# A gated complex recurrence ahead of a mixture of experts: merged four-chunk steps, a centred output norm, and statistics on ScalarE

**Trace summary.** One profiled execution on the slowest core, in us unless ns is written; L12 is line 12 of the kernel. 1 busy time (PEld: TensorE's weight loads), 2 busy tenths in 40 slices (PEclk: granted clock), 3 DMA queues, 4 the chain that ended last, 5 costly groups with the idle time before them and its releaser, 6 DMA issues.

```text
span 2992.5 us, 32067 instructions
## 1 busy us (share of the span) xinstructions
PE 2794.9 (93%) x11136; PEld 2071.5 (69%) x11136; DVE 1594.2 (53%) x2365; ACT 1232.0 (41%) x1858; POOL 306.1 (10%) x553
## 2 busy tenths in 40 slices
PE   5899889888989985999999999999999999999998
PEld 4455555555555543888888887888887888888887
DVE  4999999999999996423123223223123223223122
ACT  6666667676666652333133133133132233133122
POOL 0111111111111111001001001001001011001000
PEclk9999999999999997999999999999999999999999
DMA  3011112111111012310010010010010010010000
GB/s 121 15 42 43 44 54 70 43 42 43 42 42 42 28 57 80 104 47 12 28 47 15 25 49 10 29 46 11 29 46 12 29 46 11 29 46 11 28 15 15
DMA packets 57897, 115.79 MB, mean 39 GB/s; under 512 B 3946, under 2 KB 4080, under 8 KB 57492
## 3 DMA queue, kind: packets, MB, share of 16 engines
q1 hardware_dynamic: 57748, 113.96, 11.0%
HBM read 80.40 MB, written 33.55 MB: 38 GB/s over the span
## 4 chain that ended last, share of the span: by engine, by line
PE 59%; issue 0%; POOL 0%; ACT 0%; DVE 0%; POOLq 0%; DVEq 0%; ACTq 0%
PE psum L1151 12%; PE psum L1152 11%; PE psum L1153 11%; PE psum L1203 8%; PE psum L1205 8%; PE psum L1204 8%; PE psum L1145 1%; PE psum L1202 1%; POOL y_sc L1098 0%; POOL y_sc L1100 0%; DVE y_bn L1391 0%; DVE hid_lo L1374 0%; ACT psum L1313 0%; ACT psum L1274 0%; ACT hid_hi L1291 0%
## 5 line engine op out<-in xcount | busy, mean ns | idle before, releaser
L1374 DVE TENSOR_TENSOR hid_lo<-psum,hid_hi 128x512 fp32r<-128x512 f32 x256 | 177.1, 692 | 569.4 <-ACT hid_hi L1291 569.4
L470 PE MATMUL psum<-wout,h 128*128 128x512 f32 x1024 | 476.4, 620 | 0.0
L1367 DVE SCALAR_TENSOR_TENSOR psum<-psum,b_s,xn 128x512 f32<-128x512 f32 x128 | 97.1, 759 | 684.2 <-PE psum L1153 684.2
L1151 PE MATMUL psum<-xt_hi,sw_hi 128*128 128x512 f32 x1024 | 398.3, 389 | 0.0
L1152 PE MATMUL psum<-xt_lo,sw_hi 128*128 128x512 f32 x1024 | 398.3, 389 | 0.0
L1153 PE MATMUL psum<-xt_hi,sw_lo 128*128 128x512 f32 x1024 | 398.3, 389 | 0.0
L470 PEld LDWEIGHTS psum<-wout,h 128*128 128x128 f32 x1024 | 206.1, 201 | 242.3 <-issue 239.0
L1291 ACT ACTIVATE hid_hi<-psum 128x512 fp32r<-128x512 f32 x256 | 153.4, 599 | 372.0 <-DVE psum L1367 361.2
L453 PE MATMUL psum<-xt_hi,w_hi 128*128 128x512 f32 x512 | 233.0, 455 | 49.9 <-ACT xh L550 32.4
L1265 ACT ACTIVATE xn<-psum,b_s 128x512 f32<-128x512 f32 x128 | 88.3, 690 | 414.1 <-PE psum L1153 413.9
L1153 PEld LDWEIGHTS psum<-xt_hi,sw_lo 128*128 128x128 f32 x1024 | 192.2, 188 | 40.2
(11 more groups left out here) (147 smaller groups left out, 4791.1 us busy)
## 6 DMA issues: line engine op xcount, KB each, us to landing
rows<-in_x SPq DMA_DIRECT2D x32, 1024.0 KB, 5.4
stage<-in_w SPq DMA_DIRECT2D x72, 256.0 KB, 3.1
x_rows<-rows SPq DMA_DIRECT2D x16, 1024.0 KB, 4.3
rows<-x_rows SPq DMA_DIRECT2D x16, 1024.0 KB, 5.6
out_rows<-rows SPq DMA_DIRECT2D x16, 1024.0 KB, 4.2
stage<-in_sw SPq DMA_DIRECT2D x24, 256.0 KB, 3.5
h<-in_w_in SPq DMA_DIRECT2D x1, 2048.0 KB, 10.1
wout<-in_w_out SPq DMA_DIRECT2D x1, 2048.0 KB, 12.1
```

Source lines behind the costliest of these rows:

```text
L470: mm = pe.matmul(bank, h[:, k // KC, k % KC, j * P:(j + 1) * P], wout[:, k], start=False, stop=(k == HC - 1))
L1151: pe.matmul(bank, w_hi[:, kc, at], xt_hi[:, kc], start=(kc == 0), stop=False)
L1374: dve.tensor_tensor(hid_lo[:, k % 2], bank, hid_hi[:, k % 2].bitcast(F32), ALU.subtract).then_inc(hid_lo_done, 1)
```

**Old kernel.**

| what | value |
|---|---|
| time, median of 3 (lowest, highest) | 2993.7 us (2992.82, 2995.11) |
| profiled execution, its own time / its span | 2994.44 / 2992.5 us |
| busy, whole span: TensorE, VectorE, ScalarE, GpSimd | 93%, 53%, 41%, 10% |
| mean granted TensorE clock | 0.972 of full |
| ScalarE busy share by slice of a 40th, first sixteen | 6667676667666523 |
| VectorE busy share by slice, first sixteen | 4999999999999996 |

**Computes.**

```python
def attn(x):                      # linear recurrent unit, complex state of 512 channels
    xh = x @ w_in + b_in                                   # 512 -> 1024
    gate_x = sigmoid(block_diagonal(xh, w_gx, b_gx))       # 1024 -> 512, eight blocks
    gate_a = sigmoid(block_diagonal(xh, w_ga, b_ga))
    log_a = -8.0 * gate_a * softplus(a_real_param)
    a = exp(complex(log_a, a_imag_param * gate_a))
    xc = complex(xh[..., :512], xh[..., 512:])
    xc = sqrt(maximum(1 - exp(2 * log_a), 1e-6)) * gate_x * xc
    h = scan(h[s] = a[s] * h[s-1] + xc[s])                 # along the 2048 rows of a sequence
    return concatenate([h.real, h.imag], -1) @ w_out + b_out

x = x + layernorm(attn(layernorm(x)))
x = x + layernorm(ffn(layernorm(x)))      # a shared expert and two of eight routed ones
```

**Patch.**

- VectorE's elementwise steps (rounding, fractions, norms, gains, rotations) each cover all four chunks in one instruction, or two for the fractions and sums; GpSimd's chunk joins them. ScalarE's square roots, sines and cosines are merged likewise.
- `wout` and `b_out` have their row mean subtracted at the start, so that the output rows have mean zero. ScalarE squares them with a running sum (`y_squares`); VectorE scales and adds in one instruction (`y_add`).
- From tile 2 on ScalarE takes the statistics of the input rows (`x_statistics`): a sum, then a sum of squares.
- The transposes of tile t+1 go to the output banks, in the midst of tile t's gates; chunks are projected in natural order; the exponentials of a chunk come right after its tanhs.

The diff, cut to its core (VectorE's prologue, semaphores and the start of stage B left out for the most part):

```diff
-        POOL_CHUNKS, DVE_CHUNKS = (0,), (1, 2, 3)
-        SERVED = DVE_CHUNKS + POOL_CHUNKS
-        ORDER = (1, 5, 2, 6, 3, 7, 0, 4)
+        ORDER = tuple(range(HC))
+        TRANSPOSES_AFTER = 13
+        SPLIT_AT = 4
+        PARTS = (slice(0, 2), slice(2, 4))
...
@@ gpsimd
             def scale_y(t):
                 pool.wait_ge(y_stats, G * (t + 1))
-                wait(pool, y_normed, G * t)
-                scales(y_mv[:], y_sc[:], y_small, 3 * t, y_scaled)
+                wait(pool, x1_ready, G * t)
+                after_wait(pool)
+                pool.tensor_scalar(y_sc[:, 0], y_ss[:], 1.0 / D, EPS, ALU.mult, ALU.add).then_inc(y_small, 1)
+                pool.wait_ge(y_small, t + 1)
+                pool.tensor_tensor(y_sc[:, 0], y_sc[:, 0], neg_half[:], ALU.pow).then_inc(y_scaled, 1)
...
             def step(t):
-                cross_products(t)
-                if last(t):
-                    back_cross_products(t)
+                if not (isinstance(t, int) and t >= NT - 2):
+                    scale_x(t + 2)
                 if not first(t):
                     scale_y(t - 1)
-                if not (isinstance(t, int) and t >= NT - 2):
-                    scale_x(t + 2)
-                if not last(t):
-                    back_cross_products(t)
@@ tensor, in project_and_gates(t), after each of the sixteen ring entries r
+                    if r == TRANSPOSES_AFTER and not last(t):
+                        transposes(t + 1)
             def out_project(t, js=range(G)):
                 for j in js:
+                    if not (isinstance(t, int) and t > LAST - 2):
+                        pe.wait_ge(xt_lo_done, G * (t + 2) + j + 1)
                     if j == 0:
-                        pe.wait_ge(h_done, 2 * KC * (t + 1))
+                        pe.wait_ge(h_done, 2 * t + 1)
...
             def step(t):
-                if not last(t):
-                    transposes(t + 1, (0, 1, 2))
                 if not first(t):
-                    out_project(t - 1, (0,))
-                if not last(t):
-                    transposes(t + 1, (3,))
-                if not first(t):
-                    out_project(t - 1, (1, 2, 3))
+                    out_project(t - 1)
                 if not last(t):
                     project_and_gates(t + 1)
@@ scalar
+            def x_statistics(t):
...
+                for j in range(G):
+                    act.activation(xn[:, j], x_in[:, j], ACT.Identity,
+                                   accum_out=x_sum[:, j:j + 1]).then_inc(x_sums, 1)
+                act.wait_ge(x_sums, G * (t - 1))
+                act.activation(x_neg[:], x_sum[:], ACT.Copy, scale=-1.0 / D).then_inc(x_means, 1)
+                act.wait_ge(x_means, t - 1)
+                for j in range(G):
+                    act.activation(xn[:, j], x_in[:, j], ACT.Square, bias=x_neg[:, j:j + 1],
+                                   accum_out=x_ss[:, j:j + 1]).then_inc(x_squares, 1)
@@ scalar, in evacuate(t, part), after the two tanhs of gate n, ring entry r
+                    if n % 2 == 1:
+                        exps(t, n // 2)
+                    if r == TRANSPOSES_AFTER and not last(t):
+                        xt_high(t + 1, range(G))
...
             def norm_roots(t):
-                for c in range(KC):
-                    act.wait_ge(z_done, KC * t + c + 1)
-                    act.activation(gain[:, c], gain[:, c], ACT.Sqrt, scale=-0.25).then_inc(norm_done, 1)
+                act.wait_ge(z_done, t + 1)
+                act.activation(gain[:], gain[:], ACT.Sqrt, scale=-0.25).then_inc(norm_done, 1)
...
+            def y_squares(t, js=range(G)):
+                for j in js:
+                    act.wait_ge(out_done, G * t + j + 1)
...
+                    act.activation(tanh_x[:, j], out_bank(t, j), ACT.Square,
+                                   accum_out=y_ss[:, j:j + 1]).then_inc(y_stats, 1)
             def step(t):
-                if not last(t):
-                    xt_high(t + 1, (0, 1, 2))
-                exps(t)
-                if not last(t):
-                    xt_high(t + 1, (3,))
+                mags(t)
                 norm_roots(t)
                 sines(t)
-                mags(t)
+                if not (isinstance(t, int) and t >= NT - 2):
+                    x_statistics(t + 2)
+                if not first(t):
+                    y_squares(t - 1, range(3))
                 if not last(t):
-                    evacuate(t + 1, slice(0, 1))
+                    evacuate(t + 1, slice(0, SPLIT_AT))
                 if not first(t):
-                    y_normalise(t - 1)
-                if not last(t):
-                    evacuate(t + 1, slice(1, 6))
+                    y_squares(t - 1, (3,))
                 if not (isinstance(t, int) and t >= NT - 2):
                     normalise(t + 2)
                 if not last(t):
-                    evacuate(t + 1, slice(6, None))
+                    evacuate(t + 1, slice(SPLIT_AT, None))
@@ vector
+            for k in range(HC):
+                dve.wait_ge(wout_mean, 2 + k)
+                dve.tensor_scalar(wout[:, k], wout[:, k], wout_mv[:, k, 0:1], None,
+                                  ALU.subtract).then_inc(wout_centered, 1)
...
             def rotate_products(t):
...
+                dve.tensor_tensor(halves(cross), halves(xh), both(turns), ALU.mult).then_inc(cross_done, 1)
+                dve.wait_ge(gcos_done, t + 1)
+                dve.wait_ge(cross_done, t + 1)
+                dve.tensor_tensor(halves(xh), halves(xh), both(frac), ALU.mult).then_inc(fwd_mul_done, 1)
+                dve.wait_ge(fwd_mul_done, t + 1)
+                dve.tensor_tensor(cross[:, 1], xh[:, 0], cross[:, 1], ALU.add).then_inc(fwd_done, 1)
+                dve.tensor_tensor(cross[:, 0], xh[:, 1], cross[:, 0], ALU.subtract).then_inc(fwd_done, 1)
...
             def y_add(t, j):
-                dve.wait_ge(y_normed, G * t + j + 1)
+                dve.wait_ge(y_scaled, t + 1)
                 dve.wait_ge(xres_loaded, 16 * (t + 1))
-                dve.tensor_tensor(x_res[:, j], psum[:, OUT0 + j, :], x_res[:, j], ALU.add).then_inc(x1_ready, 1)
+                dve.scalar_tensor_tensor(x_res[:, j], psum[:, OUT0 + j, :], y_sc[:, 0, j:j + 1], x_res[:, j],
+                                         ALU.mult, ALU.add).then_inc(x1_ready, 1)
             def step(t):
-                if not last(t):
-                    xt_low(t + 1, (0, 1, 2))
-                turn_sums(t)
-                rounds(t)
+                turn_sums(t, range(KC - 1))
                 norms(t)
+                turn_sums(t, (KC - 1,))
+                rounds(t)
                 fractions(t)
-                if not last(t):
-                    xt_low(t + 1, (3,))
                 gains(t)
                 rotate_products(t)
-                if last(t):
-                    recur(t)
-                if not first(t):
-                    y_statistics(t - 1)
+                recur(t)
                 if not (isinstance(t, int) and t >= NT - 2):
-                    x_statistics(t + 2)
-                if not first(t):
-                    for j in range(G):
-                        y_add(t - 1, j)
-                if not last(t):
-                    recur(t)
+                    xt_low(t + 2, range(G))
```

More of the change, by code:

```diff
@@ L360, in scale_x @@
                 scales(x_mv[:], x_sc[:], x_small, 4 * t, x_small)
+            def scale_x(t):
+                pool.wait_ge(x_squares, G * (t - 1))
+                pool.wait_ge(xn_done, G * t)
+                after_wait(pool)
+                pool.tensor_scalar(x_sc[:, 0], x_ss[:], 1.0 / D, EPS, ALU.mult, ALU.add).then_inc(x_small, 1)
+                pool.wait_ge(x_small, 3 * t + 3)
+                pool.tensor_tensor(x_sc[:, 0], x_sc[:, 0], neg_half[:], ALU.pow).then_inc(x_small, 1)
+                pool.wait_ge(x_small, 3 * t + 4)
+                pool.tensor_tensor(x_sc[:, 1], x_neg[:], x_sc[:, 0], ALU.mult).then_inc(x_small, 1)
@@ L419, in _, with transposes @@
         def _(pe):
-            def transposes(t, js):
-                for j in js:
+            def transposes(t):
+                for j in range(G):
                     pe.wait_ge(xn_done, G * t + j + 1)
-                    evacuated(t - 1, len(RINGED) - 4 + j)
+                    if not (isinstance(t, int) and t < 3):
+                        pe.wait_ge(x1_ready, G * (t - 3) + j + 1)
                     for c in range(KC):
-                        mm = pe.transpose(psum[:, j, c * P:(c + 1) * P], xn[:, j, c * P:(c + 1) * P], ident[:])
+                        mm = pe.transpose(psum[:, OUT0 + j, c * P:(c + 1) * P], xn[:, j, c * P:(c + 1) * P],
+                                          ident[:])
                     mm.then_inc(transposed, 1)
@@ L469, in out_project @@
                     for k in range(HC):
+                        if j == 0 and k == KC:
+                            pe.wait_ge(h_done, 2 * t + 2)
```

(187 more changed lines are left out.)

127 lines of the change are left out of this document (50 added, 77 removed).

**After the run.** Run time went down by 3.2%.

The kernel after takes 2898.59 us (median of 4 runs, 2895.56 to 2900.57) against 2994.4 us before (4 runs): 95.8 us less, a ratio of 0.9679 with a 95% interval of 0.9663 to 0.9696. The forecast was 2924 us, between 2890 and 2964.

The account below looks back on a forecast made before the run. VectorE was taken to set the pace of the recurrence stage; about 5.3 us a step over some 14 steps is 74 us, less about 4 us for centring: 2993.7 - 70 = 2924 us, range 2890 to 2964 us.

Parts of the forecast that it names:

- 5.3 was forecast: Recurrence stage: the step falls from about 69.3 to 64.0 us, a gain of about 5.3 us a step.
- 14 were counted: Recurrence stage: the gain of about 5.3 us comes over some 14 steps, 74 us in all.
- VectorE sets the step, and taking work off it pays: Recurrence stage, roughly the first 1150 us: VectorE, busy 289.25 of 300 us, sets the pace; alone it would need about 61.5 us a step.
- The statistics at 5.84 us a step: VectorE's step: both statistics leave it, taking 5.84 us a step off VectorE.
- GpSimd's chunk coming back "about even, and a little to the bad": VectorE's products: two returned at 1.2 us each, three other forward chunks falling from 1.63 to about 1.2 us each.
- Merging at a net 2 us a step: VectorE's step: about 39 instructions vanish by merging, counted as a net 2 us a step after waits for whole predecessors.
- The bound of 0.15 us for a merge: VectorE: four 512-wide instructions take 2.60 us, four 1024-wide 4.62, so a merge is worth up to 0.15 us.
- Waits of 2.5 us a step: VectorE's step: 2.5 us of waits added to its own need of about 61.5 us.
- its step of 64.0 us: Recurrence stage: the step after the change, about 61.5 us of VectorE plus 2.5 us of waits.
- The start at 4 us for centring the output weights: Kernel's start: centring the output weights costs about 4 us, once.
- The strongest way to end slower, 9 us a step waiting out square root, sine and cosine: Recurrence stage: merged, VectorE waits out ScalarE some 9 us a step; step 70.5 us, about 3011 us; chance of slower 0.08.

**Why the prediction was right, and what it had wrong inside.**

The time came out faster and inside the range, 2898.6 us where 2924 was forecast. The main cause was foreseen, but four terms of the sum were mis-sized, and it is in part luck that the step's fall, 5.87 us measured where 5.3 was forecast, comes so near: the return of GpSimd's chunk, counted as nothing, gained about what merging was counted for and did not bring. The other part of the difference in time is the count of steps, 15 where 14 were counted (5.9 us), and the two ends of the stage (5.6 us shorter, where 4 us of cost were counted).

*VectorE sets the step, and taking work off it pays: held.* This is the main cause of the outcome. In the kernel before VectorE was busy 66.0 us of a 68.47 us step, and waited for ScalarE only 2.9 us in 600. Two things were taken off it. The first was GpSimd's help, which held it up: in the old kernel, with only that chunk handed to VectorE, the time fell by 31.8 us, to 2961.9 us. The second was the statistics and the output's normalisation, which stood in the middle of its order: with these left out as well the time fell by 98 us more, to 2863.8 us. Together that is 130 us; the change, which moves the statistics to ScalarE where that run left them out, gained 96.

*The statistics at 5.84 us a step: the work was right, its worth wasn't the work alone.* With the same statistics over 16 columns instead of 512, still followed by scale, normalisation and add, the old kernel without GpSimd's help gained 34 us, and waited 1.9 us a step for the normalisation. With the whole chain left out it gained 98, or 6.4 us a step. In the new kernel the output is squared on ScalarE while VectorE rotates and scans, and only the scaled add is left on VectorE. How much the centred norm brought by itself was not run alone.

*GpSimd's chunk coming back "about even, and a little to the bad": this step failed.* It read the mean of the forward products (1.63 us beside GpSimd, 1.2 without), and left out what stood beside GpSimd's other product: one scan in eight, 3.37 us instead of 1.25. The reading 1.63 was itself a mean that hid a stall: in five of the eight steps between 300 and 900 us the first of three forward products took about 3.2 us and the others 1.21, and in three the stall fell on a sine product ahead of them, 2.86 us instead of 0.69. One step of either kind, the forward products of the first and the sine products of the second (ns: least, median, most):

```profile
L766 DVE TENSOR_TENSOR cross<-xh,turns x3: 1212/1212/3172, 556.3 to 560.5; 128x1024 f32<-128x1024 f32 x3
```

```profile
L756 DVE TENSOR_TENSOR turns<-gain,sin x4: 679/690/2866, 344.2 to 348.2; 128x512 f32<-128x512 f32 x4
```

Handing the chunk back shortened the old kernel's step by 1.89 us and its time by 31.8 us, which is as much as a third of the whole gain.

*Merging at a net 2 us a step: failed.* With the merged instructions issued chunk by chunk the new kernel took 2902.65 us, 4.1 us longer, or 0.2 us a step. The merged form does take 2.8 us a step less of VectorE's time, but VectorE spends them waiting. The bound of 0.15 us for a merge was also read from an add whose source is PSUM (2.60 us for four); four products from SBUF take 2.50 us, and one merged product of the same size 2.29, so that a merge is worth 0.07 us.

*Waits of 2.5 us a step: too few.* Measured were 5.3 us a step that lead to ScalarE's work. The sum comes near all the same, as it started from the length of a step, in which VectorE was idle for some 2.5 us (it was busy 289.25 of 300 us), and counted these as its work. So its step of 64.0 us held 59.0 us of work and 5.0 of idle time, where 57.1 and 5.5 were measured. The waits come from a ring that the old kernel did not close: TensorE's output projection of one tile and the first four blocks of the next tile's projection (39.6 us), then ScalarE without a pause from its copy of the fourth block out of PSUM to its split of the next input into a high half (21.1 us, a table load of 1.28 us and 2.92 us for the four normalisations of a later tile's input among it), then VectorE's low half of that input, whose first instruction is enough, then TensorE again: 62.2 us. Moving the four normalisations to a place where ScalarE had been idle shortened the time by 22.3 us, to 2876.3 us; putting the input's statistics, 2.85 us a step, back on VectorE lengthened it by only 12.3 us.

*The start at 4 us for centring the output weights: too much.* Centring fell into a wait that VectorE had there, 27.56 us in the kernel before and 13.73 us in the one after; the first tile's `carry`, the last thing that VectorE writes for it, even comes 2.5 us sooner.

*The strongest way to end slower, 9 us a step waiting out square root, sine and cosine: it did not come.* These waits are there, 1.0 and 1.5 us a step for sine and cosine, and none for the root. (The 3011 us of that case left out the 4 us of the start; with them the sum is about 3015.)

Not settled: what the new order of transposes, tanhs and exponentials brings or costs by itself, and whether the old order would have borne the statistics on ScalarE. The old order reached a step of 60.20 us, but with the normalisation and the statistics left out, which no complete kernel can do.

**What to carry to other kernels.**

Before an engine that sets the pace is given a helper, look at the longest of its instructions while the helper runs, not at a group's mean: here two stalled instructions a step, a scan at 2.7 times its usual length and a product, outweighed the work that was handed over. When the pacing engine is relieved, look for the ring that will close next, here through two engines and one short instruction of the third, and put what does not belong in it into a wait of the engine that does it; that was worth 22 us with no work saved. A statistic that sits between a result and its use costs the chain behind it as well as its own time, so the place matters as much as the engine.

**What the runs showed of the hardware.**

VectorE's scans and products stood still beside a GpSimd product: a scan that began during one lasted 3.37 us where 1.25 is usual, a product of 128x1024 3.17 where 1.21 is, and the longest scan fell to 1.285 us once GpSimd had no product to make. The Trainium skill, in "SBUF — State Buffer", section "SBUF: two separate sides", describes the pair of ports that VectorE and GpSimd share as an exclusive lock: the instruction that starts first has the pair for its whole length, and the other blocks. The trace agrees: the scan that had begun at 513.00, before the product (513.16), took its usual 1.26 us, and the next one, begun at 514.18, was the one that stalled.

It went the other way too. GpSimd's power of 128x4 numbers took 1.01 us in the kernel before; in the kernel after it ran beside a merged product of VectorE of 4.43 us (522.39 us), and with the products issued by chunk beside one of 1.22:

```profile
522.42 5.26 POOL L381 TENSOR_TENSOR x_sc<-x_sc,neg_half 128x4 f32<-128x4 f32 x1
```

```profile
522.61 2.06 POOL L381 TENSOR_TENSOR x_sc<-x_sc,neg_half 128x4 f32<-128x4 f32 x1
```

So merging VectorE's instructions made GpSimd's scale later, here where nothing in the ring waits for it.

A sum taken along on ScalarE brings an instruction of its own, a read of the accumulator of 187 ns (203 ns when the source is PSUM). In the kernel after it lies half beside the activation that it belongs to and half beside the next one (read at 516.06 for 0.19 us, next activation at 516.15), and four sums of 512 columns start 0.61 us apart.

TensorE is close to being a limit of this stage: in the old order, with GpSimd's chunk on VectorE and the statistics and the normalisation left out, it was busy 295.36 of 300 us (VectorE 295.57) with a step of 60.20 us, at a granted clock of 1.00, the upper of its two levels (2.4 GHz).
